# A shared expert in float32 matmuls, placed between the steps of the routing, in a one-core attention and mixture-of-experts kernel

## The chip, the cores and the metric

The kernel runs on one core of a Trainium2 chip. The metric is the device time of one execution in microseconds (us), as the median of several runs. Beside it there is one execution taken by the hardware profiler, with a record of every instruction. Its engines are TensorE (PE, with its weight loads as PEld), VectorE (DVE), ScalarE (ACT), GpSimd (POOL), and SyncE (SP), which here only starts transfers.

## The reference

One attention layer with a layer norm before it, a layer norm on its output, then a mixture of experts with a layer norm behind. There are 1024 tokens (2 x 512) of width 256. The part that this case is about, cut down:

```python
def _clamped_swiglu(x, wg, wu, wd):              # ALPHA = 7.0
    g = jnp.clip(x @ wg.T, -ALPHA, ALPHA)
    u = jnp.clip(x @ wu.T, -ALPHA, ALPHA)
    return jax.nn.silu(g) * u @ wd.T

logits = flat @ router_w.T                        # 32 experts
scores = jnp.sqrt(jax.nn.softplus(logits))
_, idx = jax.lax.top_k(scores + expert_bias, 4)
...                                               # topv: the chosen scores over their sum, probs: 1024 x 32
out, _ = jax.lax.scan(body, 0, (gate_w, up_w, down_w, probs.T))   # acc + p * _clamped_swiglu
out = out + _clamped_swiglu(flat, shared_gate_w, shared_up_w, shared_down_w)
...
x = _layernorm(x + out)
```

All 1024 tokens go through the shared expert (256 to 128, gate and up, and back to 256). Each token also goes through 4 of 32 routed experts of the same size.

## The kernel before

**Numbers in parts.** Most products of float32 data are taken as three float16 matmuls: each operand is split into a high and a low half (`three`, L476: high by high, high by low, low by high). The 33 experts' weights (32 routed and, as number 32, the shared one) come in a ring of three buffers `w_in` (SP, L395 to L400), ACT writes the high half scaled by 64 (`split_hi`, L1232) and DVE the low half (`split_lo`, L773). A load of SP waits until the buffer three experts back has been split. Attention's matmuls, the router's and all transposes are plain float32.

**Stages.** Expansion of the input (0 to about 40 us). Attention over 8 tiles of 128 tokens, in a software pipeline of steps s, with one or two expert splits in each step (to about 97 us). Its last steps make the normed rows `x1`, their transposes `x1T` (ACT L1327), and the router's logits (`logits`, PE L565, banks 3 and 7). The routing turns logits into scores on DVE and ACT, in two halves of four tiles (`softplus`, `root`, `greatest`, `one_hots`; ACT's `ln_of_sum` L1340 and `inverse_root` between them). Then PE counts positions (`rank_mm` for each half, L669 and L671), then `starts_mm` (L680, L684). DVE makes slots out of them (`count_steps`, `find_slots`, `list_operands`, `step_experts`), and PE makes the list of tokens in expert order (`token_list_mm`, L701). That list lets POOL gather rows, 32 gathers of 128 rows (L440), four in flight.

**The slots.** The last stage is a loop over slots s, written out on every engine. Units 0 to 3 are the shared expert, 256 tokens each. Units 4 to 35 are pairs of steps of routed experts, 128 rows a step. In slot s PE does gate and up of unit s, turns gathered rows (`turn_rows`, L587), turns h of unit s-1, and does the down projection of unit s-2. DVE clips the gate and up of unit s out of PSUM (`clip`, L1069), writes the low half of turned rows (`low_rows`, L1042) and of h (`low_h_of`, L1079), multiplies gate and up (`gate_times_up`, L1074), copies rows for a pair (`stage`, L1063), and for a shared unit adds its result to `x1` (`shared_rows`, L1088). ACT does silu (L1389) and the high halves. Rows go back through a scatter by POOL (L447) and SP loads them again (L410) for the final sums and the last layer norm.

**The shared expert before.** Its rows are split too: ACT `high_shared` (L1372, 4 instructions) writes the high half, POOL (L429, 4 instructions) the low half `xs`. On PE, units 0 and 1 (`EARLY = 2`) stand behind `starts_mm` and ahead of the token list. Units 2 and 3 stand in slots 2 and 3. Gate and up use banks 4 and 5 in turn, down uses banks 6 and 7.

**What sets the order.** Each engine's program is written by hand and runs in order, so an instruction that waits holds all behind it. DVE's splits of the last step stand between parts of the routing's first half: in step 11, `split_lo` of the shared expert stands ahead of `root(0)`. POOL's memset of padding (L433) stands behind its four subtractions.

## Time and profile before

| | us |
|---|---|
| median of 3 runs | 277.89 |
| lowest and highest | 276.32 and 278.99 |
| the profiled execution's own time | 275.53 |
| its span in the trace | 273.4 |
| DVE busy | 196.1 (72% of the span) |
| PE busy | 185.0 (68%) |
| ACT busy | 141.9 (52%) |
| POOL busy | 79.0 (29%) |

The profiled execution is 2.36 us under the median of the runs. Times within the trace count from the start of the span. Stages by the trace: expansion to about 40 us, attention to 97, routing to 121, slots to 243, final sums to the end. The granted clock of PE is given as a share of 2.4 GHz: 1.00 is 2.4 GHz and 0.50 is 1.2 GHz. A matmul in float32 shows as two records, and so does a transpose.

### The profile page before, as it was taken

What the parts mean: (1) busy time and instruction counts of PE and PEld (TensorE: products, weight loads), DVE (VectorE), ACT (ScalarE), POOL (GpSimd) and SP (SyncE); (2) the same over time, 40 slices, a digit from 0 to 9 for tenths busy, and PEclk for the clock granted to TensorE, in tenths of its full rate; (3) what the DMA queues carried; (4) which work ended last, traced back from release to release, by engine and by line L of the source; (5) the groups of instructions that cost most, each with busy time, mean ns of one, the idle gap of its engine ahead of it and who ended that gap; (6) DMA issues with size and microseconds to landing.
All of it is one profiled execution on the core that took longest, in us unless ns stands there. A gap on an engine that the chain in (4) does not pass through costs nothing.

```text
span 273.4 us, 5200 instructions
## 1 busy us (share of the span) xinstructions
PE 185.0 (68%) x1488; PEld 144.1 (53%) x1488; DVE 196.1 (72%) x520; ACT 141.9 (52%) x341; POOL 79.0 (29%) x83
## 2 busy tenths in 40 slices
PE   0599972999986362768699999989988984100000
PEld 0344430678985252556488888878977973100000
DVE  2897668489798889967799888768767871107881
ACT  2798567457776441154335666646545454405533
POOL 0000032000010006036575664000367675713310
PEclk9999995599999555656999999999999999855555
DMA  6946655633666600003233322000022222259512
GB/s 194 346 164 221 181 179 162 174 106 127 176 169 178 196 15 0 0 22 96 78 98 85 91 79 79 2 2 2 31 88 98 89 101 82 100 170 340 180 38 77
DMA packets 16872, 31.54 MB, mean 115 GB/s; under 512 B 2512, under 2 KB 9808, under 8 KB 16848
## 3 DMA queue, kind: packets, MB, share of 16 engines
q1 hardware_dynamic: 13776, 22.84, 26.7%
q0 software_dynamic: 3072, 8.39, 9.7%
q8 instruction: 14, 0.23, 0.4%
q14 instruction: 10, 0.08, 0.1%
HBM read 24.93 MB, written 6.29 MB: 114 GB/s over the span
## 4 chain that ended last, share of the span: by engine, by line
PE 34%; DVE 27%; DMA 17%; issue 7%; ACT 7%; POOL 5%; SPq 0%; DVEq 0%; ACTq 0%
PE bank L476 16%; DMA front<-in_experts 7%; POOL choice_rows L447 5%; DVE w_lo L773 4%; PE bank L546 4%; DMA choice_rows<-cst,home 4%; PE bank L532 3%; DMA w_hi<-choice_rows 3%; PE bank L511 2%; PE bank L634 2%; DVE rings L1069 2%; ACT w_hi L1232 2%; PE bank L587 2%; DMA logit_work<-x_rows,token 1%; PE bank L597 1%
## 5 line engine op out<-in xcount | busy, mean ns | idle before, releaser
L447 POOL DMA_INDIRECT choice_rows<-cst,home x32 | 31.7, 990 | 41.3 <-DVE cst L1096 32.1
L440 POOL DMA_INDIRECT logit_work<-x_rows,token x32 | 31.5, 984 | 29.0 <-DVE token L1018 13.5
L773 DVE SCALAR_TENSOR_TENSOR w_lo<-front,w_hi 128x768 f16<-128x768 f32 x33 | 32.7, 1002 | 8.4 <-ACT w_hi L1232 8.4
L1232 ACT ACTIVATE w_hi<-front 128x768 f16<-128x768 f32 x33 | 27.6, 838 | 10.9 <-DMA front<-in_experts 10.6
L1069 DVE TENSOR_SCALAR rings<-bank 128x512 f32<-128x512 f32 x36 | 24.7, 687 | 10.2 <-PE bank L476 10.1
L1401 ACT ACTIVATE rings<-bank 128x256 f16<-128x256 f32 x32 | 12.3, 383 | 31.7 <-PE bank L634 31.6
L1406 ACT ACTIVATE middle<-bank 128x256 f32 x64 | 24.3, 379 | 4.8 <-ACT middle L1406 4.8
L476 PE MATMUL bank<-w_hi,oh 128*128 x128 | 23.7, 273 | 3.9 <-DVE rings L1069 2.0
L476 PE MATMUL bank<-rings,w_hi 128*128 128x128 f16 x256 | 25.8, 220 | 0.0
L476 PE MATMUL bank<-w_hi,logit_work 128*128 x128 | 23.6, 273 | 0.5 <-DVE logit_work L1063 0.4
L476 PE MATMUL bank<-rings,w_lo 128*128 128x128 f16 x128 | 23.7, 219 | 0.0
L476 PEld LDWEIGHTS bank<-rings,w_hi 128*128 x256 | 20.2, 98 | 1.5 <-issue 0.5
L1389 ACT ACTIVATE rings<-rings 128x256 f32<-128x256 f32 x36 | 14.9, 413 | 11.7 <-DVE rings L1069 11.3
L1079 DVE TENSOR_TENSOR rings<-bank,rings 128x256 f16<-128x256 f32 x32 | 13.4, 419 | 9.8 <-ACT rings L1401 9.7
L476 PE MATMUL bank<-w_lo,logit_work 128*128 x64 | 17.4, 273 | 0.0
L476 PE MATMUL bank<-w_lo,oh 128*128 x64 | 17.4, 272 | 0.0
L1074 DVE TENSOR_TENSOR rings<-rings 128x256 f32<-128x256 f32 x36 | 15.0, 418 | 1.3 <-ACT rings L1389 0.9
L476 PE MATMUL bank<-w_hi 128*128 128x512 f16 (+1 forms) x36 | 14.1, 393 | 2.6 <-DVE w_lo L788 2.1
L476 PEld LDWEIGHTS bank<-w_hi,oh 128*128 128x128 f16 x128 | 12.5, 97 | 6.5 <-issue 5.3
L422 POOL COPY middle<-sc 128x4096 f16<-128x4096 f16 x1 | 3.6, 3593 | 38.4 <-PE bank L476 38.4
L597 PE MATMUL bank<-cst,middle 128*128 128x128 f32 x64 | 10.1, 280 | 6.2 <-ACT middle L1406 6.2
L476 PE MATMUL bank<-w_lo,w_hi 128*128 128x512 f16 (+1 forms) x36 | 14.2, 393 | 0.0
(185 smaller groups left out, 475.1 us busy)
## 6 DMA issues: line engine op xcount, KB each, us to landing
front<-in_experts SPq DMA_DIRECT2D x33, 384.0 KB, 3.4
w_hi<-choice_rows SPq DMA_DIRECT2D x8, 512.0 KB, 8.5
front<-in_x SPq DMA_DIRECT2D x2, 512.0 KB, 4.6
x_rows<-z_sb SPq DMA_DIRECT2D x8, 128.0 KB, 3.1
out<-front SPq DMA_DIRECT2D x8, 128.0 KB, 1.7
cst<-in_consts SPq DMA_DIRECT2D x1, 740.5 KB, 7.7
middle<-in_expand SPq DMA_DIRECT2D x1, 576.0 KB, 5.0
middle<-in_expand SPq DMA_DIRECT2D x1, 512.0 KB, 6.4
```

The lines of the kernel that those rows point to most:

```text
L440: pool.indirect_dma_start(xg[:, j % AHEAD, :], None, x1_dram.ap(), bass.IndirectOffsetOnAxis(ap=token[:, j:j + 1], axis=0)).then_inc(gath[ ...
L447: pool.indirect_dma_start(y_dram.ap(), bass.IndirectOffsetOnAxis(ap=home[:, j:j + 1], axis=0), y_sb[:, j % 4, :], None).then_inc(homed[j % ...
L476: mm = pe.matmul(dst, lefts[c][a_], rights[c][b_], start=(c == 0 and a_ + b_ == 0), stop=(c == n - 1 and a_ == 1))
L597: mm = pe.transpose(bank[YT[b % 2]][:, (i * DC + c) * P:(i * DC + c + 1) * P], yd[:, c, (2 * b + i) * P:(2 * b + i + 1) * P], ident)
L773: dve.scalar_tensor_tensor(out=w_lo[:, cols], in0=w_in[:, e % RING, :], scalar=UP, in1=w_hi[:, cols], op0=ALU.mult, op1=ALU.subtract).then ...
L1069: dve.tensor_scalar(gu[:, u % 2, :], bank[GU[u % 2]][:, :], ALPHA * UP, -ALPHA * UP, ALU.min, ALU.max).then_inc(clipped, 1)
L1074: dve.tensor_tensor(hh[:, u % 2, :].rearrange("p (i n) -> p i n", i=2), sg[:, u % 2, :].rearrange("p (i n) -> p i n", i=2), halves_of(u)[1 ...
L1079: dve.tensor_tensor(hTs[:, u % 3, 1, :], hh[:, u % 2, :] if u < SHARED else bank[HT[u % 2]][:, 0:2 * P], hTs[:, u % 3, 0, :], ALU.subtract ...
L1232: act.activation(w_hi[:, e * WE:(e + 1) * WE], w_in[:, e % RING, :], ACT.Copy, scale=UP).then_inc(whi_ready, 1)
L1389: act.activation(sg[:, u % 2, :].rearrange("p (i n) -> p i n", i=2), halves_of(u)[0], ACT.Silu, scale=1.0 / UP).then_inc(silu_ready, 1)
L1401: act.activation(hTs[:, u % 3, 0, :], source, ACT.Copy).then_inc(hth_ready, 1)
L1406: act.activation(yd[:, :, bass.ds(row, W)], bank[DN[u % 2]][:, i * DC * W:(i + 1) * DC * W].rearrange("p (c n) -> p c n", c=DC), ACT.Copy, ...
```

## The change

The shared expert's weights are no longer split. Number 32 is taken out of the ring and out of both splits. Its 768 float32 columns are loaded as they are, in two transfers of 192 KB, into the room of `w_hi` and `w_lo` that held its halves (`shared_w`). Gate and up are 4 float32 matmuls of 256 columns a unit where there were 12 in float16. Down is 2 float32 matmuls of 256 columns where there were 6 in float16. The rows are read from `x1T` as they are, so the 4 splits on ACT and the 4 subtractions on POOL are gone. So are the high and low halves of h for the four shared units. Down reads `hh` directly, which makes `gate_times_up` of units 2 to 5 wait for a down projection two units back.

Gate and up of the four units are placed on PE around the routing's steps, each in a bank of its own (4 to 7). The clips of units 0 and 1 stand ahead of the token list on DVE. Down of a shared unit stands one slot earlier, and so does `shared_rows`. ACT loads the table for silu with one tiny instruction at the end of the routing's ACT work.

```diff
+        shared_w = [w[:, E * WE:EW * WE].bitcast(F32) for w in (w_hi, w_lo)]
...
-            with sp.Fori(1, EW // RING) as n:
+            with sp.Fori(1, E // RING) as n:
...
+            for e in range(E // RING * RING, E):
+                sp.wait_ge(wlo_ready, e - RING + 1)
+                sp.dma_start(w_in[:, e % RING, :], experts[:, e, :]).then_inc(ld_w[e % RING], 16)
+            sp.wait_ge(ex_done, 2 * JOBS)
+            for n in range(2):
+                sp.dma_start(shared_w[n], experts[:, E, n * WE // 2:(n + 1) * WE // 2]).then_inc(ld_shared, 16)
...
-            for u in range(SHARED):
-                pool.wait_ge(xsh_ready, u + 1)
-                toks = slice(u * 2 * P, (u + 1) * 2 * P)
-                pool.tensor_tensor(xs[:, DC:2 * DC, toks], x1T[:, :, toks], xs[:, 0:DC, toks], ALU.subtract).then_inc(xsl_ready, 1)
...
             def shared_gate_up_mm(u):
+                toks = slice(u * 2 * P, (u + 1) * 2 * P)
+                for half in range(2):
+                    for c in range(DC):
+                        n, at = divmod(2 * c + half, 3)
+                        mm = pe.matmul(bank[SHARED_GU[u]][:, half * 2 * P:(half + 1) * 2 * P], shared_w[n][:, at * P:(at + 1) * P],
+                                       x1T[:, c, toks], start=(c == 0), stop=(c == DC - 1))
+                mm.then_inc(gu_done, 1)
+
+            def shared_down_mm(u):
+                pe.wait_ge(hh_ready, u + 1)
                 if u >= 2:
+                    pe.wait_ge(shared_ready, u - 1)
+                else:
+                    pe.wait_ge(clipped, u + 3)
+                for i in range(2):
+                    mm = pe.matmul(bank[DN[u % 2]][:, i * D:(i + 1) * D], hh[:, u % 2, i * P:(i + 1) * P],
+                                   shared_w[1][:, P:3 * P], start=True, stop=True)
+                mm.then_inc(dn_done, 1)
...
             def gate_times_up(u):
                 dve.wait_ge(silu_ready, u + 1)
+                if 2 <= u < SHARED + 2:
+                    dve.wait_ge(dn_done, u - 1)
...
             step_experts()
+            clip(0)
+            clip(1)
             token_list()
             step_rows()
 
             for s in range(LAST_SLOT):
-                if s < UNITS:
+                if 2 <= s < UNITS:
                     clip(s)
...
-                if 1 <= s <= UNITS:
+                if SHARED < s <= UNITS:
                     low_h_of(s - 1)
...
-                if 0 <= s - 3 < SHARED:
-                    shared_rows(s - 3)
+                if 0 <= s - 2 < SHARED:
+                    shared_rows(s - 2)
...
-            for u in range(SHARED):
-                high_shared(u)
+
+            act.activation(rs[:, 0:1], rs[:, 0:1], ACT.Silu).then_inc(act_, 1)
```

Three places show what moved. First, PE between the router's last logits (bank 7 from `rt_w`) and the two halves of the counting (`oh` by `sc16` into bank 0), before:

```order
L565 MATMUL bank7<-rt_w,middle 128x32 [waits x1t_ready]
L565 MATMUL bank7<-rt_w,middle 128x32
L669 MATMUL bank0<-oh,sc16 128x256 [waits smax_ready,oh_ready]
L671 MATMUL bank0<-oh,sc16 128x32
...
L669 MATMUL bank0<-oh,sc16 128x160
L671 MATMUL bank0<-oh,sc16 128x32
L669 MATMUL bank0<-oh,sc16 128x128 [waits oh_ready]
```

and of the change:

```order
L567 MATMUL bank7<-rt_w,middle 128x32 [waits x1t_ready]
L567 MATMUL bank7<-rt_w,middle 128x32
L613 MATMUL bank4<-middle,w_hi 128x256 [waits x1t_ready,y1_ready,ld_shared]
L613 MATMUL bank4<-middle,w_hi 128x256 x2
L613 MATMUL bank4<-middle,w_lo 128x256
L672 MATMUL bank0<-oh,sc16 128x256 [waits smax_ready,oh_ready]
...
L674 MATMUL bank0<-oh,sc16 128x32
L613 MATMUL bank5<-middle,w_hi 128x256 x3
L613 MATMUL bank5<-middle,w_lo 128x256
L672 MATMUL bank0<-oh,sc16 128x128 [waits oh_ready]
```

Unit 0 stands ahead of the first half of the counting and unit 1 ahead of the second. Units 2 and 3 follow `starts_mm`, ahead of the token list.

Second, PE from the end of the routing to the first pair. Banks 6 and 7 take the down projections, banks 2 and 3 turned rows, and `w_row` holds the numbers of the pairs' experts. Of the change:

```order
L693 MATMUL bank1<-cst,row_col 1x128
L624 MATMUL bank6<-w_lo,rings 128x256 [waits clipped,hh_ready]
L624 MATMUL bank6<-w_lo,rings 128x256
L589 MATMUL bank2<-cst,logit_work 128x128 [waits gath0]
...
L624 MATMUL bank7<-w_lo,rings 128x256 [waits clipped,hh_ready]
L624 MATMUL bank7<-w_lo,rings 128x256
L589 MATMUL bank3<-cst,logit_work 128x128 [waits gath2]
...
L589 MATMUL bank2<-cst,logit_work 128x128 [waits gath0,xt_ready]
...
L624 MATMUL bank6<-w_lo,rings 128x256 [waits shared_ready,hh_ready]
L624 MATMUL bank6<-w_lo,rings 128x256
L729 TENSOR_LOAD w_row [waits te_loaded]
```

Before, this place held gate and up of units 2 and 3 (24 matmuls in float16) and the down projections of units 0 and 1 (12). Now it holds the down projections of units 0, 1 and 2, six matmuls in float32.

Third, DVE from the token list (`token`) to the first staged pair (`oh<-front`), before:

```order
L1069 TENSOR_SCALAR rings<-bank4 128x512 [waits gu_done,vec]
L1079 TENSOR_TENSOR rings<-rings 128x256 [waits hth_ready]
L1074 TENSOR_TENSOR rings<-rings 128x256 [waits silu_ready]
L1069 TENSOR_SCALAR rings<-bank5 128x512 [waits gu_done]
L1042 TENSOR_TENSOR front<-bank2,front 128x2x256 [waits xth_ready]
L1079 TENSOR_TENSOR rings<-rings 128x256 [waits hth_ready]
L1074 TENSOR_TENSOR rings<-rings 128x256 [waits silu_ready]
L1054 TENSOR_LOAD r_row [waits pad_ready,te_loaded]
```

and of the change:

```order
L1079 TENSOR_SCALAR rings<-bank6 128x512 [waits gu_done,vec]
L1085 TENSOR_TENSOR rings<-rings 128x256 [waits dn_done,silu_ready]
L1099 SCALAR_TENSOR_TENSOR z_sb<-bank6,z_sb 128x512 [waits x1_stored,dn_done]
L1079 TENSOR_SCALAR rings<-bank7 128x512 [waits gu_done]
L1051 TENSOR_TENSOR front<-bank2,front 128x2x256 [waits xth_ready]
L1085 TENSOR_TENSOR rings<-rings 128x256 [waits dn_done,silu_ready]
L1063 TENSOR_LOAD r_row [waits pad_ready,te_loaded]
```

The low halves of h are gone, `shared_rows` of unit 0 has moved ahead, and `gate_times_up` of units 2 and 3 now waits for a down projection (`dn_done`).

## Rows read from the trace of the kernel before

**Rows 1.** Chain that ended last, 90 to 110 us: start us, us, engine and line
```profile
92.91 0.30 DVE logit_work L915
...
94.61 0.95 DVE w_lo L773
...
96.12 0.30 DVE score L926
96.45 0.30 DVE logit_work L931
...
97.28 0.29 DVE logit_work L901
...
98.25 0.18 DVE topf L941
...
102.06 1.15 DVE score L926
103.23 1.14 DVE logit_work L931
...
105.68 1.30 DVE topf L941
...
109.58 0.18 DVE ntd L965
```
**Rows 2.** Timeline, 90 to 108 us: start us, us, engine, line, instruction, idle before
```profile
90.33 1.83 DVE L773 SCALAR_TENSOR_TENSOR w_lo<-front,w_hi 128x768 f16<-128x768 f32 x2
91.83 0.84 ACT L1232 ACTIVATE w_hi<-front 128x768 f16<-128x768 f32 x1 [1.51 <-DMA front<-in_experts]
...
95.91 1.06 PE L565 MATMUL bank<-rt_w,middle 128*128 128x32 f32 x4 [0.47 <-ACT middle L1327]
...
101.90 4.58 POOL L429 TENSOR_TENSOR middle<-middle 128x512 f16<-128x512 f32 x4 [22.32 <-ACT middle L1372]
...
106.42 0.52 POOL L433 MEMSET front<- 128x512 f16 x1
...
107.76 0.29 PE L669 MATMUL bank<-oh,sc 128*128 128x128 f16 x1 [5.17 <-DVE oh L942]
```
**Rows 3.** Timeline of PE: float32 matmuls of 256 columns at 1.2 GHz
```profile
53.54 1.91 PE L546 MATMUL bank<-middle,rings 128*128 128x256 f32 x4
```
**Rows 4.** Chain: eight records of the same float32 matmuls at 2.4 GHz
```profile
68.22 1.73 PE bank L546 x8
```
**Rows 5.** Busy us of PE, PEld, DVE, ACT, POOL; then PE's granted clock, DMA
```profile
127.00:128.00 1.00, 1.00 (x10) 0.80 (x8) 0.16 (x1) 0.60 (x2) 0.82 (x1) 0.79 0.39 102
```
**Rows 6.** Chain from the token list to the first pair, and one later step
```profile
117.42 2.44 PE bank L701 x32
...
121.94 2.72 PE bank L476 x12
124.65 0.85 PE bank L587 x4
...
130.13 0.33 DVEq L1054
...
131.89 1.51 PE bank L476 x12
...
143.27 0.60 DVE z_sb L1088
```
**Rows 7.** Chain: the longest wait of PE for a gather
```profile
166.39 3.83 DMA logit_work<-x_rows,token
```
**Rows 8.** Costliest groups: clip and low half of h: busy us, mean ns
```profile
L1069 DVE TENSOR_SCALAR rings<-bank 128x512 f32<-128x512 f32 x36 | 24.7, 687 | 10.2 <-PE bank L476 10.1
...
L1079 DVE TENSOR_TENSOR rings<-bank,rings 128x256 f16<-128x256 f32 x32 | 13.4, 419 | 9.8 <-ACT rings L1401 9.7
```
**Rows 9.** The same view, two stretches of the slots
```profile
139.10:143.90 4.80, 4.80 (x46) 3.97 (x45) 4.78 (x14) 2.12 (x6) 3.65 (x4) 1.00 0.33 97
...
149.50:165.00 15.50, 14.68 (x158) 13.27 (x159) 13.44 (x35) 10.29 (x28) 9.71 (x11) 1.00 0.30 88
```

More of the change, by code:

```diff
@@ L33 @@
 UNITS = SHARED + PAIRS
-EARLY = 2
 DIV_SHIFT = 7
@@ L606, in shared_gate_up_mm @@
             def shared_gate_up_mm(u):
-                pe.wait_ge(xsl_ready, u + 1)
-                if u >= 2:
-                    pe.wait_ge(clipped, u - 1)
-                toks = slice(u * 2 * P, (u + 1) * 2 * P)
-                rows = [[xs[:, part * DC + c, toks] for part in range(2)] for c in range(DC)]
-                for half in range(2):
-                    mm = three(bank[GU[u % 2]][:, half * 2 * P:(half + 1) * 2 * P],
-                               [weights_of(E, (2 * c + half) * P, P) for c in range(DC)], rows)
-                mm.then_inc(gu_done, 1)
+                toks = slice(u * 2 * P, (u + 1) * 2 * P)
[7 more added lines that the diff above has]
+                pe.wait_ge(hh_ready, u + 1)
+                if u >= 2:
+                    pe.wait_ge(shared_ready, u - 1)
[5 more added lines that the diff above has]
+                mm.then_inc(dn_done, 1)
             def gate_up_mm(u, experts):
@@ L637, in down_mm @@
             def down_mm(u, experts):
-                pe.wait_ge(ht_ready, u + 1)
-                if u < SHARED:
-                    if u >= 2:
-                        pe.wait_ge(shared_ready, u - 1)
-                    for i in range(2):
-                        mm = three(bank[DN[u % 2]][:, i * D:(i + 1) * D], [[hTs[:, u % 3, part, i * P:(i + 1) * P] for part in range(2)]],
-                                   [weights_of(E, 4 * P, 2 * P)])
-                else:
-                    if u >= SHARED + 2:
-                        pe.wait_ge(y_put, 2 * (u - SHARED - 1))
-                    else:
-                        pe.wait_ge(shared_ready, u - 1)
-                    for i, expert in enumerate(experts):
-                        for c in range(DC):
-                            at = (i * DC + c) * W
-                            mm = three(bank[DN[u % 2]][:, at:at + W], [weights_of(expert, (4 + c) * P, P)],
-                                       [[hTs[:, u % 3, part, i * W:(i + 1) * W] for part in range(2)]])
+                pe.wait_ge(ht_ready, u - SHARED + 1)
+                if u >= SHARED + 2:
+                    pe.wait_ge(y_put, 2 * (u - SHARED - 1))
+                else:
+                    pe.wait_ge(shared_ready, u - 1)
+                for i, expert in enumerate(experts):
+                    for c in range(DC):
+                        at = (i * DC + c) * W
+                        mm = three(bank[DN[u % 2]][:, at:at + W], [weights_of(expert, (4 + c) * P, P)],
+                                   [[hTs[:, u % 3, part, i * W:(i + 1) * W] for part in range(2)]])
                 mm.then_inc(dn_done, 1)
@@ L703, in token_list_mm @@
                 mm.then_inc(list_done, 1)
+            pe.wait_ge(ld_shared, 32)
+            pe.wait_ge(y1_ready, T)
+            pe.wait_ge(x1t_ready, T)
+            shared_gate_up_mm(0)
             rank_mm(0)
+            shared_gate_up_mm(1)
             rank_mm(1)
             starts_mm()
-            pe.wait_ge(wlo_ready, EW)
-            pe.wait_ge(y1_ready, T)
-            pe.wait_ge(x1t_ready, T)
+            shared_gate_up_mm(2)
             pe.wait_ge(r_dve, 6)
-            for u in range(EARLY):
-                shared_gate_up_mm(u)
+            shared_gate_up_mm(3)
             token_list_mm()
@@ L734, in _ @@
                     step_values(pair)
-                if EARLY <= s < SHARED:
-                    shared_gate_up_mm(s)
-                elif SHARED <= s < UNITS:
+                if pair == 0:
+                    pe.wait_ge(wlo_ready, E)
+                if SHARED <= s < UNITS:
                     gate_up_mm(s, experts_of[pair])
@@ L819, in _ @@
                                           in1=cst[:, C_MASK:C_MASK + S], op0=ALU.mult, op1=ALU.add))
-            experts_left = iter(range(EW))
+            experts_left = iter(range(E))
             for b in range(B):
@@ L1077, in low_h_of @@
             def low_h_of(u):
-                dve.wait_ge(hth_ready, u + 1)
-                dve.tensor_tensor(hTs[:, u % 3, 1, :], hh[:, u % 2, :] if u < SHARED else bank[HT[u % 2]][:, 0:2 * P],
+                dve.wait_ge(hth_ready, u - SHARED + 1)
+                dve.tensor_tensor(hTs[:, u % 3, 1, :], bank[HT[u % 2]][:, 0:2 * P],
                                   hTs[:, u % 3, 0, :], ALU.subtract).then_inc(ht_ready, 1)
@@ L1260, in _ @@
             high_expand(slice(X_VAL, NEXP), ld_val)
-            experts_left = iter(range(EW))
+            experts_left = iter(range(E))
             for b in range(B):
```

43 lines of the change are left out of this document (17 added, 26 removed).

## Prediction

> **What bounds the kernel now.** I read the chain that ended last first, then the timeline at the places that the diff touches, then the busy time by stage. From 90 to 121 us the chain runs nearly all on DVE: the routing's scores, with one stop at 94.61 for the low half of the shared expert's weights [rows 1]. The reader is to see there that the same operations have very different lengths in the two halves of the routing. The timeline tells why: POOL subtracts and clears just then [rows 2]. From 121 us the chain alternates between PE and DVE, and from 149.5 us to the end of the pairs PE is busy 14.68 of 15.50 us and sets the pace [rows 9]. The gathers, scatters and final sums hang on the pairs, so I take a shift of the pairs to go through to the end as it is. Only what moves the start of the pairs counts.
>
> **1. The last split, up to the routing.** ACT waits 1.51 us for the transfer of expert 32 and splits it until 92.67. The scores of the first half stand behind that, at 92.91. DVE's own two splits end at 92.16 [rows 1, 2]. Without expert 32 the scores go at 92.2: 0.7 us earlier, and with them the last rows of x1, their transposes and the last logits (95.91 for 1.06 us, now ending at 96.3). DVE would be at the copy of the logits (97.28) 0.7 + 0.95 = 1.65 us earlier, at 95.6, but has to wait for those logits until 96.35. Gain so far: 0.93 us. The shared weights come over the queue of SP behind expert 31 and ahead of the stores of x1. They have some 10 us until PE asks for them, so I put their cost at 0.
>
> **2. DVE beside POOL.** Three operations cost 0.30, 0.30 and 0.18 us in the first half and 1.15, 1.14 and 1.30 us in the second [rows 1]. That is 0.85 + 0.84 + 1.12 = 2.81 us. POOL's subtractions fill 101.90 to 106.48 and its memset ends at 106.94. The last slow cast ends at 106.98 [rows 1, 2]. The subtractions are gone, so I count 2.81 us. The memset stays. It will run as soon as the last x1 is stored, near 97 us, in the first half. It can hold a DVE operation for 0 to 0.52 us, its own length. I take 0.3, since the cast at 98.25 will then be about there. The Trainium skill ("SBUF — State Buffer", "SBUF: two separate sides") says that the port pair which VectorE and GpSimd share is an exclusive lock for a whole instruction, and that a VectorE operation with two SBUF inputs is stopped only by a GpSimd operation that reads SBUF. By that rule a memset could stop only the cast, and the term would be 0 if the two miss each other; the sum would then be 0.3 us better.
>
> The second half's one-hots are ready at 107.71 - 0.93 - 2.81 + 0.3 = 104.3.
>
> **3. Float32 on PE in the routing.** Two float32 matmuls of 256 columns take 1.91 us at 1.2 GHz [rows 3] and four take 1.73 us at 2.4 GHz [rows 4], so a unit is 3.8 or 1.73 us. Unit 0 starts at 96.3 behind the logits. The clock before is 1.2 GHz there. In the slots it rose at about 127.2 after work that began at 121.94 [rows 5, 6], 5.3 us later. Here PE works without a break from 95.2, so I take a rise at 101. Unit 0 ends at 100.1, 1.6 us behind the first half's one-hots, which come some 0.9 us after the cast at 98.25 and now 0.6 us earlier, at 98.5 [rows 1]. The second half of the counting takes 1.69 us at 1.2 GHz (107.76 to 109.45) [rows 2]. The first has 2.1 times its columns (3840 to 1792), so 3.6 us: 0.9 us at 1.2 GHz and 1.35 us at 2.4 GHz, to 102.35. Unit 1 takes 1.73 us, to 104.1. So the second half of the counting can start at 104.3 as its data come, and takes 0.85 us, to 105.15. DVE goes on 4.3 us earlier than at 109.58 [rows 1]. If the clock never rises, unit 1 ends at 107.5 and the gain is 0.3 us: these are the two ends.
>
> **4. To the token list.** DVE's chain to the operands of the list is untouched: 117.42 becomes 113.1. Units 2 and 3 need 3.5 us on PE from 106.9 at 2.4 GHz: hidden behind DVE. At 1.2 GHz they need 7.6 us and end at 114.5, 1.4 us late. The two clips (0.69 us each [rows 8]) follow `step_experts` at 114.1 and end at 115.5. The list, 2.44 us at 1.2 GHz [rows 6], ends at 115.55. They cost 0, and would cost up to 1.2 us of a gain if the list ran at 2.4 GHz. ACT's table load lies in idle time before and after: 0. Token list: -4.3 us.
>
> **5. To the first pair.** Before, DVE started slot 0 at 121.2, now at 116.9. It does two products of 0.42, the chosen scores of the first half (1.5 us) and clip 2, until 119.9. Only then may PE start down 0, because clip 2 frees its bank. At 1.2 GHz this is 1.91 us [rows 3], to 121.85. Product 2 waits for it, then `shared_rows` (0.60 [rows 6]) and clip 3 follow, to 123.6. Down 1 runs until 125.5, the first turned rows of bank 3 (0.85 at 1.2 GHz [rows 6]) until 126.4. The next rows need gathers 4 and 5. They are released at 122.7 by the first turned rows, and the second lands 1.25 + 3.8 us later at worst, at 127.8, by the longest wait seen [rows 7]. The rows are turned until about 128, and down 2 stands between them and the pair: 0.86 to 1.91 us. DVE has its pair staged before that: product 3 ends at 126.0 and PE could start 1.8 us after it, as from 130.13 to 131.89 [rows 6]. So the first pair starts at 129.2 (128.3 to 130.3) instead of 131.89: 2.7 us of the 4.3 are left. Its 12 matmuls take 1.51 us at 2.4 GHz, and 2.72 us at 1.2 GHz [rows 6]. I take the rise to come with the pair and charge 0.1.
>
> **6. In slots 4 to 8.** DVE no longer has the low half of h of unit 3 (0.42 us [rows 8]) nor one `shared_rows` (0.60). PE has one float32 down (0.86) for two in parts, 0.64 each. Both engines are full there, PE 4.80 of 4.80 us and DVE 4.78 [rows 9], so only what both lose counts: 0.4 to 1.0, taken as 0.6.
>
> **Sum.** 2.7 - 0.1 + 0.6 = 3.2 us. Against the profiled execution, 275.53 - 3.2 = 272.3. The median stands 2.36 us above that execution, so the forecast is 277.9 - 3.2 = **274.7 us**.
>
> **The rivals.** *A. The start of the pairs keeps little.* The downs in float32 run at 1.2 GHz with PE idle between them, gather 5 lands late, and the first pair is still at 1.2 GHz. It starts at 130.3 and takes 1.2 us more. The gain is 1.6 - 1.2 + 0.6 = 1.0 us: 276.9. For it speaks that PE waits for DVE twice in this stretch. Against it, that the wait of rows 7 is the longest one for a gather.
>
> *B. More is kept.* PE is at 2.4 GHz from the first down on. Down 0 and down 1 are each 1.0 us shorter, and both stand on the path. The first pair starts at 127.4 and the gain is 4.4 + 0.6 = 5.0: 272.9. Against it, that PE idles for over 3 us ahead of down 0, as it does ahead of the token list, which ran at half the clock.
>
> *C. Slower: float32 at 1.2 GHz throughout.* The clock does not rise in the routing nor until the pairs. The counting then gains 0.3 us, but units 2 and 3 occupy PE from 110.9 to 118.5, and the token list starts 1.1 us later than before. From there step 5 gives the first pair at 129.2 + 5.4 = 134.6, 2.7 us late, plus 1.2 for its own clock, minus 0.6: 3.3 us slower, 281.2. It decides once units 2 and 3 end after 117.4. Against it speaks that PE has fewer breaks in the routing than before, and that the clock did rise within the work begun at 121.94 [rows 5, 6].
>
> **How the numbers follow.** The forecast's case (gain 2.3 to 4.3) gets 0.50, A (gain below 2.3) 0.22, B (above 4.3) 0.22, C 0.06. A measurement of this kernel can tell about 1% from no change, 2.8 us. Of the forecast's case 0.7 lies above that, so faster is 0.35 + 0.22 = 0.57, same 0.15 + 0.22 = 0.37, slower 0.06. The range runs from B with the memset missing its cast and both ends of step 6 good, a gain of 6.0 (271.9), to A a little worse, a gain of 0.7 (277.2). It leaves out C and the edges, under 2 in 10. The likeliest case's own range is 273.6 to 275.6.
>
> **What would show it.** In the profile after: the score operations of the second half at 0.3 us each, with no POOL work beside them (step 2). The last logits some 0.7 us earlier (step 1). Four float32 matmuls ahead of each half of the counting, the second half starting right when its one-hots are ready, and a granted clock of 1.00 by then (step 3). The token list at about 113 us, with clips under it (step 4). The first pair behind down 2 and not behind DVE, at 129.2 (step 5). The stretch from there to the end as long as before, less 0.6 us. I am wrong if the counting's second half waits for unit 1, if units 2 and 3 reach into the token list, or if the pairs, once started earlier, wait for gathers and give the time back.

## The result, and the profile after

| | before | after |
|---|---|---|
| median of 4 runs | 277.11 | 269.39 |
| lowest and highest | 275.3 and 278.99 | 269.0 and 269.67 |
| the profiled execution's own time | 275.53 | 269.21 |
| its span | 273.4 | 267.4 |

The ratio is 0.972, with an interval of 0.9648 to 0.9792: the kernel is faster. Ratios here and below are of the fast runs alone and not the quotients of the medians. The profiled execution is 6.3 us shorter where the prediction had 3.2. The median of 269.39 stands beside a forecast of 274.7 and is below the range of 271.9 to 277.2. The kernel before took 277.11 us here and 275.23 (11 runs) in a later batch, where the changed kernel took 269.92 (6 runs; 0.9759, interval 0.9701 to 0.9816). The gain is 5 to 8 us, and the two profiled executions agree with it.

First the chain that ended last, 88 to 131 us, of the changed kernel. Its rows answer to [rows 1] and [rows 6].

```profile
89.03 0.06 DVE z_sb L876
...
95.66 1.07 PE bank L567 x4
...
96.82 0.29 DVE logit_work L910
...
101.60 0.30 DVE score L935
...
103.54 0.18 DVE topf L950
...
105.92 0.18 DVE ntd L974
...
113.77 2.42 PE bank L704 x32
...
120.37 2.06 PE bank L624 x4
...
124.29 2.05 PE bank L624 x4
...
128.32 1.20 PE bank L624 x4
129.52 1.32 PE bank L478 x12
```

The reader is to see four things. The last float32 logits end at 96.73 and DVE's copy (L910) starts right behind them. The score (L935) and the cast (L950) of the second half cost 0.30 and 0.18 us, as in the first; L940 between them costs 0.30. The token list is at 113.77. The first pair (L478, 129.52) stands directly behind down 2 (L624).

The timeline of the same kernel for PE, DVE and POOL in the routing, which answers to [rows 2]:

```profile
96.53 2.91 PE L613 MATMUL bank<-middle,w_hi 128*128 128x256 f32 x6
99.23 1.06 PE L613 MATMUL bank<-middle,w_lo 128*128 128x256 f32 x2
102.58 1.54 PE L613 MATMUL bank<-middle,w_hi 128*128 128x256 f32 x6
103.96 0.59 PE L613 MATMUL bank<-middle,w_lo 128*128 128x256 f32 x2
...
114.69 1.28 DVE L1079 TENSOR_SCALAR rings<-bank 128x512 f32<-128x512 f32 x2
116.23 0.29 DVE L1027 TENSOR_REDUCE token<-bank 128x32 int32<-128x128 f32 x1 [0.25 <-PE bank L704]
...
96.23 0.53 POOL L435 MEMSET front<- 128x512 f16 x1 [15.90 <-DMA x_rows<-z_sb]
```

Unit 0 runs at 1.2 GHz and unit 1 at 2.4 GHz. The busy time by stretch shows the clock (PE, PEld, DVE, ACT, POOL, then PE's granted clock):

```profile
96.00:101.00 5.00, 5.00 (x19) 3.86 (x19) 3.22 (x19) 1.69 (x6) 0.53 (x1) 0.50 0.00 0
101.00:102.00 1.00, 1.00 (x16) 0.91 (x14) 0.90 (x4) 1.00 (x1) 0.00 (x0) 0.71 0.00 0
102.00:106.00 4.00, 3.68 (x56) 3.08 (x52) 3.76 (x18) 0.35 (x2) 0.00 (x0) 1.00 0.00 0
```

**Where the time went.** The front of the program, which neither the change nor DVE's order touches, differs by some tenths between executions. So I count from one DVE operation ahead of all edits, the normalising of a tile (`z_sb`), which stands in the changed kernel at 89.03 (above) and before at 88.44. For the end of the pairs I take POOL's last scatter. These rows of the kernel before, from its timeline, are new:

```profile
88.44 0.41 DVE L867 TENSOR_SCALAR z_sb<-rings,mv,rs 128x256 f32<-128x256 f32 x1 [0.29 <-DVE rs L864]
...
239.48 0.97 POOL L447 DMA_INDIRECT choice_rows<-cst,home  x1 [0.30 <-issue]
```

and in the changed kernel the last gather and the last scatter:

```profile
163.30 1.05 POOL L442 DMA_INDIRECT logit_work<-x_rows,token  x1 [0.30 <-issue]
...
234.18 0.97 POOL L449 DMA_INDIRECT choice_rows<-cst,home  x1 [0.30 <-issue]
```

| us after `z_sb` | before | after | change | forecast |
|---|---|---|---|---|
| copy of the last logits | 8.84 | 7.79 | -1.05 | -0.93 |
| DVE's first count | 21.14 | 16.89 | -4.25 | -4.3 |
| token list on PE | 28.98 | 24.74 | -4.24 | -4.3 |
| first pair on PE | 43.45 | 40.49 | -2.96 | -2.7 |
| last gather | 77.95 | 74.27 | -3.68 | -3.2 |
| last scatter | 151.04 | 145.15 | -5.89 | -3.2 |
| end of the span | 184.96 | 178.37 | -6.59 | -3.2 |

Down to the last gather the forecast holds within 0.5 us. Behind it 2.2 us are gained in a stretch where the two programs do the same work: it takes 73.09 us (239.48 - 166.39, [rows 7]) before and 70.88 (234.18 - 163.30). Another 0.7 us falls behind the last scatter; its cause stays open. The front gives 0.6 us back. The experiments had to find what shortened the stretch between the last gather and the last scatter.

### The profile page after: what moved, and what is told of

Its sections match the earlier page's. It is cut to its first block, busy times and chain, and to the rows that moved or that the text cites. A ratio compares the mean times of both kernels' runs of the same rounds, so it can differ in the third digit from the quotient of the medians.

```text
span 267.4 us, 5124 instructions
## 1 busy us (share of the span) xinstructions
PE 189.3 (71%) x1464; PEld 147.7 (55%) x1464; DVE 191.0 (71%) x515; ACT 137.6 (51%) x333; POOL 74.6 (28%) x79
## 4 chain that ended last, share of the span: by engine, by line
PE 38%; DVE 26%; DMA 15%; ACT 7%; issue 7%; POOL 5%; ACTq 0%; DVEq 0%; SPq 0%; POOLq 0%
PE bank L478 16%; DMA front<-in_experts 6%; DMA choice_rows<-cst,home 5%; DVE w_lo L782 5%; POOL choice_rows L449 4%; PE bank L548 4%; PE bank L534 3%; PE bank L589 3%; PE bank L513 2%; PE bank L624 2%; DVE front L1184 2%; PE bank L644 2%; ACT w_hi L1245 2%; DMA logit_work<-x_rows,token 1%; DMA w_hi<-choice_rows 1%
## 5 line engine op out<-in xcount | busy, mean ns | idle before, releaser
L442 POOL DMA_INDIRECT logit_work<-x_rows,token x32 | 31.5, 983 | 36.1 <-DVE token L1027 20.1
L782 DVE SCALAR_TENSOR_TENSOR w_lo<-front,w_hi 128x768 f16<-128x768 f32 x32 | 32.0, 1011 | 8.8 <-ACT w_hi L1245 8.8
L1245 ACT ACTIVATE w_hi<-front 128x768 f16<-128x768 f32 x32 | 26.8, 837 | 9.9 <-DMA front<-in_experts 9.8
L478 PE MATMUL bank<-w_hi,oh 128*128 x128 | 23.7, 273 | 3.2 <-DVE rings L1079 3.1
L478 PE MATMUL bank<-rings,w_hi 128*128 128x128 f16 x256 | 25.7, 220 | 0.0
L478 PE MATMUL bank<-w_hi,logit_work 128*128 x128 | 23.8, 273 | 0.0
L478 PE MATMUL bank<-rings,w_lo 128*128 128x128 f16 x128 | 23.7, 219 | 0.0
L478 PEld LDWEIGHTS bank<-rings,w_hi 128*128 x256 | 20.4, 98 | 0.9
L478 PE MATMUL bank<-w_lo,oh 128*128 x64 | 17.4, 273 | 0.0
L478 PE MATMUL bank<-w_lo,logit_work 128*128 x64 | 17.4, 272 | 0.0
L478 PE MATMUL bank<-w_hi 128*128 128x512 f16 (+1 forms) x36 | 14.5, 403 | 2.1 <-DVE w_lo L797 2.1
L478 PEld LDWEIGHTS bank<-w_hi,oh 128*128 128x128 f16 x128 | 12.5, 98 | 5.8 <-issue 4.6
L599 PE MATMUL bank<-cst,middle 128*128 128x128 f32 x64 | 11.0, 298 | 4.9 <-ACT middle L1408 4.9
L478 PE MATMUL bank<-w_lo,w_hi 128*128 128x512 f16 (+1 forms) x36 | 14.4, 401 | 0.0
L478 PE MATMUL bank<-w_hi,w_lo 128*128 128x512 f16 (+1 forms) x36 | 14.4, 401 | 0.0
```

The costliest lines, as they stand in the source:

```text
L442: pool.indirect_dma_start(xg[:, j % AHEAD, :], None, x1_dram.ap(), bass.IndirectOffsetOnAxis(ap=token[:, j:j + 1], axis=0)).then_inc(gath[ ...
L478: mm = pe.matmul(dst, lefts[c][a_], rights[c][b_], start=(c == 0 and a_ + b_ == 0), stop=(c == n - 1 and a_ == 1))
L599: mm = pe.transpose(bank[YT[b % 2]][:, (i * DC + c) * P:(i * DC + c + 1) * P], yd[:, c, (2 * b + i) * P:(2 * b + i + 1) * P], ident)
L782: dve.scalar_tensor_tensor(out=w_lo[:, cols], in0=w_in[:, e % RING, :], scalar=UP, in1=w_hi[:, cols], op0=ALU.mult, op1=ALU.subtract).then ...
L1245: act.activation(w_hi[:, e * WE:(e + 1) * WE], w_in[:, e % RING, :], ACT.Copy, scale=UP).then_inc(whi_ready, 1)
```

## The experiments

The stretch from the last gather to the last scatter is called S below. All times are medians; S is from each kernel's one profiled execution. The first two kernels, x_pool and x_late ran in one batch (before: 275.99), changed (timed), b_nopool, x_downs and x_best in a second (275.23), x_split2, x_pad and b_pad in a third (276.09), and x_best_pad in a fourth (276.01). Kernels of different batches are compared by what each takes against the kernel before of its own batch.

| kernel | us | ratio to before, interval | S |
|---|---|---|---|
| before, again | 276.63 (1 run) | | 73.2 |
| changed, again | 270.33 (1 run) | | 71.4 |
| changed, timed | 269.92 | 0.9759 (0.9701 to 0.9816) | 70.7 |
| x_split2 | 271.60 | 0.9873 (0.9815 to 0.993) | 70.7 |
| b_nopool | 270.96 | 0.9822 (0.9773 to 0.9871) | 75.2 |
| x_pool | 273.61 | 0.9887 (0.9837 to 0.9938) | 70.7 |
| x_late | 273.42 | 0.9914 (0.9878 to 0.9949) | 70.5 |
| x_downs | 268.12 | 0.9729 (0.9679 to 0.9778) | 69.8 |
| x_best | 267.84 | 0.9718 (0.9668 to 0.9768) | 70.5 |
| x_pad | 272.83 | 0.9899 (0.9841 to 0.9957) | 73.1 |
| b_pad | 275.13 | 0.9976 (0.9942 to 1.001) | 71.2 |
| x_best_pad | 270.52 | 0.9826 (0.9769 to 0.9884) | 71.4 |

### Both kernels once more

> The kernel before, unchanged, for a second profile. If the gain that the slots and the final scatters show (about 2.8 us past the start of the first pair) is the change's, the stretch from the first pair's matmuls to the last scatter takes 107.6 us again, as in the first profile (131.9 to 239.5). If it is chance in how that stretch runs, it differs by a us or more from that.

> The changed kernel, unchanged, for a second profile. The stretch from the first pair to the last scatter took 104.7 us (129.5 to 234.2). If the gain there is the change's, it is 104.7 within some tenths again; if it is chance, it moves toward 107.6.

> The changed kernel, unchanged, timed beside the kernels below on one chip, and a third profile of it. If the stretch from the first pair to the last scatter is shortened by the change, it takes about 105 us again (104.8 and 105.9 in the two profiles of it, 107.6 and 107.7 in the two of before). The gain should be 5 to 7.5 us.

The kernel before took 276.63 us with S = 73.2, the changed one 270.33 and 269.92 with S = 71.4 and 70.7. So the shorter stretch belongs to the program and is no accident of one execution. The stretch that the expectations name, from the first pair to the last scatter, took 107.7 us in the second profile of before. In the second and third of the changed kernel it took 105.7 and 105.6, where 104.7 within some tenths had been expected. So of the 2.9 us of the first two profiles about 2 repeat.

### Step 1: the last split back (x_split2)

```diff
-            for e in range(E // RING * RING, E):
+            for e in range(E // RING * RING, EW):
...
-            experts_left = iter(range(E))
+            experts_left = iter(range(EW))
```

This on SP, and on DVE and ACT, whose split number 32 writes an idle region.

> The changed kernel with expert 32 still loaded into the ring and split by ACT and DVE as before (into an idle region, nothing reads it), so the two last splits and the wait for their transfer are back. By step 1 of the prediction the scores of the first half start 0.7 us later and the copy of the logits 0.9 us later, and the kernel takes 0.9 us more than the changed one, about 270.5 us where that takes 269.6. The rival: the logits wait for something else (the stores of x1, the clearing by POOL), and it takes as long as the changed one within 0.3 us.

The chain of this kernel:

```profile
98.13 0.29 DVE logit_work L915
```

Its `z_sb` is at 88.58, so the copy comes 9.55 us behind it where the changed kernel has 7.79: 1.76 us. Of these 0.57 are a longer wait for the transfer of expert 32 (ACT stands 2.08 us for it; before, 1.51 [rows 2]). The rest, 1.19, is near the 0.93 of step 1. What it costs the kernel is less sure: against the kernel before of each batch it is 0.8 us by the medians and 3.1 us by the ratios, whose intervals just touch. The rival, that something else holds the logits, falls by the chain: the copy moves by 1.76 us and waits for nothing but DVE's own order.

### Step 2: POOL beside DVE (x_pool, b_nopool)

x_pool puts four subtractions of the same shape back on POOL, on an idle buffer:

```diff
+            for u in range(SHARED):
+                toks = slice(u * 2 * P, (u + 1) * 2 * P)
+                pool.tensor_tensor(idle[:, 0:DC, toks], x1T[:, :, toks], x1T[:, :, toks], ALU.subtract)
```

> The changed kernel with four subtractions of 128x512 on POOL put back at the place where they stood before (their result goes to an idle buffer and is not used). If the lock between POOL and DVE is worth what step 2 counted, the one-hots of the second half come 2.5 to 2.8 us later and the kernel is 2.5 to 2.8 us slower than the changed one. If PE's float32 work had been the limit there anyway, it is slower by under 1 us.

b_nopool is the kernel before without them. The low half of the shared rows is written as zero by ACT, so that the shared products lack that part:

```diff
-                pool.tensor_tensor(xs[:, DC:2 * DC, toks], x1T[:, :, toks], xs[:, 0:DC, toks], ALU.subtract).then_inc(xsl_ready, 1)
...
+                act.activation(xs[:, DC:2 * DC, toks], x1T[:, :, toks], ACT.Copy, scale=0.0).then_inc(xsl_ready, 1)
```

> The kernel before with the four subtractions on POOL left out: the low half of the shared expert's rows is written by ACT as zero, so the shared expert's products lack that part. Step 2 says the second half's scores then cost 0.3 us an operation, the counting starts 2.8 us earlier and the kernel gains 2.5 to 2.8 us. If what follows in the slots takes it back, or if the float32 form is what shortened the slots and the scatters, the stretch from the first pair to the last scatter stays at 107.6 us here; if earlier routing alone shortens it, it falls toward 105.

The chain of x_pool, and then the row of its POOL from the timeline:

```profile
101.73 1.17 DVE logit_work L940
...
102.93 1.02 DVE logit_work L941
...
103.97 1.02 DVE score L942
105.02 1.02 DVE logit_work L947
```

```profile
101.71 4.18 POOL L439 TENSOR_TENSOR middle<-middle 128x512 f16<-128x512 f32 x4 [20.73 <-ACT logit_work L1366]
```

The chain of b_nopool:

```profile
101.43 0.30 DVE score L924
...
103.37 0.19 DVE topf L939
```

In x_pool four DVE operations of 0.30 us take 1.02 to 1.17 us each, while one subtraction of POOL takes 4.18 / 4 = 1.05. In the kernel before it is 4.58 / 4 = 1.15 against 1.15 and 1.14 [rows 1, 2]. One DVE operation thus lasts as long as one POOL instruction. By the Trainium skill ("SBUF — State Buffer", "SBUF: two separate sides") the pair of ports that both share is locked for a whole instruction, and these rows agree.

x_pool takes 3.3 us more than the changed kernel in the same batch (273.61 to 270.33, which is a single run). Counted from `z_sb`, its second half's one-hots come 3.0 us later (17.76 to 14.72), a little over the 2.5 to 2.8 expected, as here four operations are held and no cast.

In b_nopool all is back at 0.30, and from the score (L924) to the second half's one-hots it takes 2.15 us, where before it took 4.95 (102.06 to 107.01). That is 2.80, the 2.81 of step 2, and the pairs and the last gather come 3.0 us earlier from `z_sb` too. By the medians the kernel before takes 4.3 us less without its subtractions (270.96 to 275.23). The 1.5 us above step 2 are not explained. The profiled execution does not show them: its own time is 273.45, the slowest of its six, and its stretch from the first pair to the last scatter is neither the 107.6 nor the 105 of the expectation but 109.7 (its S is the longest of all, as told below). So about half of what the change brings, 2.8 of 5.9 us by the traces, came from work that was taken off POOL; by the medians it would be more.

### Step 3: the place of the products (x_late)

```diff
-            shared_gate_up_mm(0)
             rank_mm(0)
-            shared_gate_up_mm(1)
             rank_mm(1)
             starts_mm()
+            shared_gate_up_mm(0)
+            shared_gate_up_mm(1)
             shared_gate_up_mm(2)
```

> The changed kernel with gate and up of all four shared units behind the counting, none between its halves. The float32 work between the halves keeps PE's clock at 2.4 GHz for the second half by my account: without it the second half runs at 1.2 GHz (0.85 us more), and four units of 1.7 to 3.8 us stand ahead of the token list from 106.9 us: 7 us at 2.4 GHz end at 113.9, 0.8 late, and with the rise on the way at about 116.5, 3 us late. I expect 2 to 3.5 us slower than the changed kernel. If the placing does not matter, since DVE hides it, it is equal within 0.5 us.

The timeline of PE in x_late:

```profile
108.33 2.93 PE L613 MATMUL bank<-middle,w_hi 128*128 128x256 f32 x6
...
117.61 2.37 PE L704 MATMUL bank<-middle 128*128 128x32 f16 x32
```

All four units stand behind the counting, the first at 1.2 GHz, and the token list waits for them. It stands 27.73 us behind `z_sb` (89.88 to 117.61) where the changed kernel has 24.74, 3.0 us more. The kernel takes 3.1 us more than the changed one in the same batch (273.42 to 270.33, a single run), within the 2 to 3.5 expected. In the changed kernel the same matmuls lie in PE's waits for DVE and cost nothing.

### Step 5: the start of the pairs (x_downs, x_best)

x_downs gives the four shared downs banks of their own and puts them ahead of the turned rows. x_best also turns the rows of gathers 4 and 5 behind the first pair.

```diff
-                if u >= 2:
-                    pe.wait_ge(shared_ready, u - 1)
-                else:
-                    pe.wait_ge(clipped, u + 3)
...
-                    mm = pe.matmul(bank[DN[u % 2]][:, i * D:(i + 1) * D], hh[:, u % 2, i * P:(i + 1) * P],
+                    mm = pe.matmul(bank[SHARED_DN[u]][:, i * D:(i + 1) * D], hh[:, u % 2, i * P:(i + 1) * P],
...
-                for b in turned_in(s):
+                if 0 <= s - 1 < SHARED:
+                    shared_down_mm(s - 1)
+                for b in [2] * (s == SHARED) + [b for b in turned_in(s) if s >= SHARED or b < 2]:
```

> The changed kernel with the shared units' down projections in banks 4 to 7 (each in the bank of its own gate and up, which is clipped by then) and ahead of the turned rows on PE. DVE's products of units 2 and 3 then wait for no down projection (2.3 and 1.7 us in the profile after). By step 5, PE's order with gathers 4 and 5 is the limit of the first pair, so only about 1 us is gained there: the first pair 0.5 to 1.5 us earlier, the kernel 0.5 to 1.5 us faster than the changed one. If the waits on the downs were themselves the limit, it gains 2.5 us or more.

> As x_downs, and PE turns the rows of gathers 4 and 5 behind the first pair's gate and up instead of ahead of it. The first pair then needs gathers 0 and 1 alone, about 2.5 us earlier than in the changed kernel. If the start of the pairs passes through to the end, the kernel is 2 to 3 us faster than the changed one; if the gathers give it back in the next slots, under 1 us.

The starts here are those of the first matmul in PE's timeline, 129.36 in the changed kernel. In x_downs the first pair starts at 128.47, 0.9 us earlier: gathers 4 and 5 hold it, as step 5 said. The kernel takes 268.12 us, 1.8 less than the changed one in the same batch, where 0.5 to 1.5 had been expected; the intervals of the ratios overlap. In x_best the first pair starts at 124.96, 4.4 us earlier, where 2.5 had been expected. From there to the last gather it takes 36.1 us where the changed kernel takes 33.9, and 1.5 us of that are waits of PE for gathers, four instead of one. PE's waits from 128 to 240 us, first of the changed kernel, then of x_best (total us, times, longest):

```profile
PE bank L589 <- DMA logit_work<-x_rows,token: 0.5, 1, 0.5
```

```profile
PE bank L590 <- DMA logit_work<-x_rows,token: 2.0, 4, 0.9
```

So half of the earlier start is given back to the gathers. x_best is the best kernel of the study. Its 267.84 us stand beside 269.92 of the changed one in the same batch, with intervals of the ratios that overlap.

### What shortens S: where the instruction fetches fall (x_pad, b_pad, x_best_pad)

The four kernels with the shared work changed in the middle (x_split2, x_pool, x_late, x_downs) all keep S at 69.8 to 70.7, whatever their time. So neither the start nor the state of the routing makes it. One difference that all of them share with the changed kernel is that PE's program is 24 matmuls and 24 weight loads shorter. In the DMA queues of the profile there are, besides gathers and scatters, single packets of 16 KB on a queue called "instruction". So the theory was that PE's instructions are fetched in blocks, by the same DMA engines, at fixed places of the program, and that a gather or scatter in flight at such a place lands late. x_pad is the changed kernel with PE's program restored to the old length, by matmuls that nobody reads, in time when PE is idle. b_pad moves the fetches of the kernel before.

```diff
             shared_gate_up_mm(3)
+            for n in range(24):
+                pe.matmul(bank[3][:, 0:32], ones16, before16[:, 0:32], start=True, stop=True, skip_group_check=True)
             token_list_mm()
```

```diff
             rank_mm(0)
+            pe.wait_ge(r_dve, 1)
+            for n in range(104):
+                pe.matmul(bank[3][:, 0:32], ones16, before16[:, 0:32], start=True, stop=True, skip_group_check=True)
             rank_mm(1)
```

> The changed kernel with 24 tiny matmuls (128x32 into the idle bank 3) on PE behind the shared products of unit 3 and ahead of the token list, in idle time of PE. They give PE's program about as many instructions as before the change and compute nothing that is read. Theory H1 (the stretch from the last gather to the last scatter, 70.9 to 71.2 us after the change and 73.1 before it, depends on where in the program the instruction fetches fall, and these meet the gathers and scatters elsewhere now): the last gather is slow again (3.8 us instead of 3.0 from issue to landing), that stretch is back at about 73 us, and the kernel takes about 2 us more than the changed one, some 271.5 us where that takes 269.5. Theory H2 (the work of the shared expert that left the slots makes it, or the state that the pairs start in): the stretch stays at 71 us and the time within 0.5 us of the changed kernel.

> The kernel before with 104 tiny matmuls (128x32 into bank 3, nothing reads them) on PE between the first half's counting and the second's, while PE waits for DVE: they move PE's instructions behind them to other places relative to the instruction fetches, about where they lie after the change. H1 (fetches meet other gathers and scatters): the stretch from the last gather to the last scatter gets shorter than its 73.1 us by 1 to 2 us with nothing else changed in the slots, and the kernel takes 1 to 2 us less, plus up to 0.8 us from the clock that the second half of the counting may now find raised. H2 (the slots' own work makes the stretch): it stays at 73.1 us, and the kernel gains 0 to 0.8 us.

The DMA view over 1.2 us from 0.8 us behind the issue of the last gather (queue and kind: packets, MB, share of 16 engines). Before, 167.2 to 168.4:

```profile
q0 software_dynamic: 41, 0.11, 31.7%
q8 instruction: 1, 0.02, 5.4%
```

x_pad, 165.4 to 166.6:

```profile
q0 software_dynamic: 38, 0.09, 30.2%
q8 instruction: 1, 0.02, 5.9%
```

The changed kernel, 164.1 to 165.3, where no other queue moves anything:

```profile
q0 software_dynamic: 43, 0.11, 34.9%
```

And b_pad, 168.5 to 169.7:

```profile
q0 software_dynamic: 47, 0.13, 38.0%
```

The chain of x_pad there:

```profile
164.60 3.95 DMA logit_work<-x_rows,token
...
168.60 0.33 PE bank L589
```

That is the row before of 3.83 us [rows 7], back in the changed kernel. In the same place the chain of the changed kernel holds only PE:

```profile
163.98 0.44 PE bank L589 x4
...
164.63 1.98 PE bank L478 x24
```

The changed kernel has late gathers too (the 14th lands after 3.65 us and the 27th after 3.88, each with such a packet in flight), but PE waits for a gather only once, for 0.5 us. A late landing costs time only where an engine needs it.

The scatters show the same, and one of them can be followed. The 20th scatter of the kernel before is issued at 222.34. A block of instructions (16 KB, 1.58 us on its DMA engine) starts at 224.10, while the scatter is under way, and it lands after 4.50 us. ACT's next write to the scatters' buffer (L1415) waits for it, ACT's next copy for PE (L1406) stands behind that, and PE's turning back (L597) waits for the copy. The chain, with ACT's row of the timeline in the middle:

```profile
222.34 4.50 DMA choice_rows<-cst,home
...
226.95 0.60 ACT L1415 ACTIVATE cst<-bank 128x512 f32<-128x512 f32 x1 [1.84 <-DMA choice_rows<-cst,home]
...
227.87 0.66 PE bank L597 x4
```

x_pad, at its 20th scatter too:

```profile
220.72 4.33 DMA choice_rows<-cst,home
```

In the changed kernel the 20th scatter takes 2.4 us. A block meets the 23rd and 24th (4.46 and 3.51 us), near the end of the pairs, where it costs less. So S has two parts. The first scatter comes 28.8 us behind the last gather before and 28.7 in x_pad, but 27.9 to 28.2 in the three profiles of the changed kernel. From the 21st to the 23rd scatter it takes 4.0 us before and in x_pad (3.6 in the second profile of before), and 2.5 to 2.6 in the changed kernel.

PE's longest wait for ACT's copy of the turned-back rows is 3.2 us of 6.2 before and 3.1 of 6.1 in x_pad, but 2.3 of 4.9 in the changed kernel and 2.3 of 5.0 in b_pad. (The sum alone is no measure: in the second profile of before it is 4.2, with a longest of 2.8 and S at 73.2.) The rows of before and of the changed kernel:

```profile
PE bank L597 <- ACT middle L1406: 6.2, 5, 3.2
```

```profile
PE bank L599 <- ACT middle L1408: 4.9, 4, 2.3
```

S is 73.1 and 73.1 in before and x_pad, and 70.9 and 71.2 in the changed kernel and b_pad. 24 matmuls that compute nothing, in idle time, cost the changed kernel 2 us by the medians and 4 by the ratios (each against before of its own batch; the intervals, 0.9841 to 0.9957 and 0.9701 to 0.9816, do not overlap). Between the profiled executions' spans it is 2.4 to 3.5 us (270.9 to 268.5, 268.1 and 267.4). Neither the start nor the clock explains it: in x_pad the token list stands 24.75 us and the first pair 40.43 us behind `z_sb` (24.74 and 40.49 in the changed kernel), and the granted clock over S is 0.98 in before and x_pad, 0.96 in the changed kernel and 0.95 in b_pad, higher where S is longer. The theory that the work of the slots makes S falls.

The 14 traces hold 448 scatters. None of the 254 without a block of instructions (8 or 16 KB) in flight took more than 2.7 us to land. Of the 194 with one, 89 took more, up to 4.5. So a block does not always delay a transfer, but where a scatter was late one was there. Of the gathers six took over 3.3 us without a block, all of them among the first three of their kernel, so those have some other cause.

b_pad shows the other side: its S is 1.9 us shorter, but a fetch now meets its second gather, 3.65 us to landing, and the first pair starts 1.8 us later behind `gather 0` (13.2 us to 11.4). About 0.8 of this is the wait for that gather. The other 0.9 is the clock, which is 1.2 GHz for all of the next 18 matmuls, 3.85 us where before they took 2.98. Its chain, and below it the row of before:

```profile
121.35 3.65 DMA logit_work<-x_rows,token
...
125.74 3.85 PE bank L476 x18
```

```profile
125.51 2.98 PE bank L476 x18
```

So its time is 275.13 us, 1.0 less than before in the same batch, with an interval (0.9942 to 1.001) that holds no change at all. H1 was right on S, and its 1 to 2 us on the kernel are not shown. b_nopool belongs here too: a fetch meets its last gather, which takes 4.39 us, and its S is the longest at 75.2. Its profiled execution, 273.45 us, was also the slowest of its six.

```profile
162.87 4.39 DMA logit_work<-x_rows,token
```

The last one asked whether x_best depends on the place of the fetches as well.

```diff
             shared_gate_up_mm(3)
+            for n in range(64):
```

> The version of x_best (267.8 us, 0.972 of the kernel before) with 64 tiny matmuls (128x32 into the idle bank 3, nothing reads them) on PE between the shared products of unit 3 and the token list, in idle time: about half of what lies between two instruction fetches in the slots. H1 (the place of the fetches makes part of the time): other gathers and scatters land late than in x_best, and the stretches from the first pair to the last gather (36.1 us in x_best) and from there to the last scatter (70.5) change by 0.5 to 2 us in either direction with no other change in the slots; the kernel moves with them. H2 (only the work counts): both stretches stay within 0.3 us, and the kernel within 0.5 us.

Against before of its own batch it takes 1.9 us more than x_best by the medians and 3.0 by the ratios. In its profile, from the first pair to the last gather it is 39.7 us against 36.1, and S is 71.4 against 70.5 (237.82 - 166.41). One gather takes 4.91 us to land. This one is not clean, however. The profiled execution, 273.38 us, was the slowest of its six, and PE's granted clock fell to 1.2 GHz again around the first pair. In x_best and then x_best_pad:

```profile
127.00:130.00 3.00, 1.65 (x11) 0.87 (x9) 2.36 (x8) 1.50 (x3) 1.68 (x2) 1.00 0.25 72
```

```profile
127.00:130.00 3.00, 3.00 (x15) 2.37 (x14) 1.17 (x2) 0.00 (x0) 0.95 (x1) 0.56 0.30 87
```

How much of the 1.9 to 3.0 us is the clock's and how much the fetches', stays open.

## Why the prediction was right and wrong

**Step 1, right.** 1.05 us for 0.93. The copy waits 0.70 us for the last logits, as said.

**Step 2, right.** 2.80 us for 2.81, by b_nopool. The memset cost nothing where I had taken 0.3: it lies at 96.23 to 96.76, while DVE waits for the logits.

**Step 3, right.** The counting behind unit 0 starts at 100.08, where the forecast had 100.1. The clock rose between 101 and 102, where I had taken 101. Unit 1 ends at 104.5 instead of 104.1, and the one-hots are ready at 104.45 instead of 104.3, so the counting waits for unit 1 by some hundredths at most. DVE's first count comes 4.25 us earlier for 4.3. Rival C, with the clock at half throughout, did not come.

**Step 4, right.** The two clips (114.69 to 115.97) lie under the list and the list is 4.24 us earlier for 4.3. It ran at 1.2 GHz (2.42 us), so the clips cost nothing.

**Step 5, right.** Down 2 stands ahead of the pair, which starts at 129.52 for 129.2: 2.96 us for 2.7. Down 0 and down 1 take 2.06 and 2.05 us, at 1.2 GHz. Rival B saw the first pair at 127.4, and that is not how its time came about: a gain above 4.3 us came, but not at the start of the pairs.

**Step 6, right as far as it reaches.** To the last gather the slots gave 0.7 us for 0.5 (0.6 less the 0.1 for the clock).

**What failed.** The forecast was 5.3 us too high (274.7 to 269.4): 3.1 us between the profiled executions (272.3 to 269.2) and 2.2 us in the step from there to the median.

Of the 3.1 us, 2.2 come from the sentence in the first part, "I take a shift of the pairs to go through to the end as it is". Between the last gather and the last scatter the unchanged code is 2.2 us shorter. The runs show in its place that the shorter program of PE moves the fetches of its instructions off the gather of [rows 7] and off the scatter that PE's turning back waits for. The sentence rested on PE being busy "to the end of the pairs", but the row for it [rows 9] ends at 165. Behind the last gather PE is idle for 14.2 of 73.1 us, and there the landings of single transfers count. The busy times of that stretch, as in [rows 9]:

```profile
166.39:239.48 73.09, 58.91 (x639) 52.01 (x636) 46.22 (x116) 38.51 (x104) 31.75 (x33) 0.98 0.17 60
```

I had the row of 3.83 us in hand, and used it as the worst case of a gather without asking what made it long. The rest of the 3.1 is 0.5 us ahead of the last gather, the open 0.7 behind the last scatter, and 0.4 outside the span, less the 0.6 of the front. With PE's program at the old length the changed kernel is 3.3 us faster than before in the same batch (272.83 to 276.09), and the sum had said 3.2. That the two are so near is partly luck. The interval of that ratio spans 1.2 to 4.4 us, and x_pad has a late gather of its own (4.54 us to landing, PE waits 1.7) that the kernel before does not have there.

**The median.** This term failed as well. The sum was subtracted from 277.9, the median of three runs. Over the later batches the same kernel had medians of 275.2 to 276.1. The 2.36 us between it and its profiled execution was mostly scatter of three runs; in the changed kernel the two differ by 0.18.

**The range.** Its lower end has a slip: B's gain of 5.0, the memset's 0.3 and the 0.4 of step 6 are 5.7 us, not 6.0.

## What to carry to other kernels

Work on POOL can cost DVE's time, as here 2.8 us of DVE's chain: look for DVE operations that last as long as the POOL instruction beside them. Where a stretch of unchanged code gets shorter or longer, compare the landings of single transfers and look whether an instruction fetch lies among them. Before a gain of 1% is credited to an edit that also changes the number of instructions, run it once with the number restored by idle ones.

## What was not expected of the hardware

A block of 16 KB of instructions comes through the same DMA engines as the data, and an indirect gather or scatter that it meets can land late: gathers at 3.83, 3.95 and 4.39 us with a fetch in their window, where most take 2.8. The place of the fetches follows the number of PE's instructions, and 24 idle matmuls were worth about 2 us in S. Why one packet of 16 KB among some 40 delays the gather so much (whether by its engine alone or by the queue behind it) was not tried.
